# DLRM tower: twelve one-hot tables instead of thirteen, sixty gathers, and table subtractions in two halves

## What was changed

One-hot tables go from thirteen to twelve: table 23 is gathered for all four tiles, so every tile has 15 gathers, 60 in all. Tables 25 and 24 are the two that are looked up in an early and a late half. The low part of every table is subtracted in two halves; from the third table on, each half comes just ahead of the one-hots that it goes with. The end of the program is reordered: in tile 3 the first layer is written block by block, two blocks stand ahead of the transpose of the sums (`turn_sums`), half of the second layer of tile 2 stands behind `turn_fold(3)`, and steps of earlier tiles change places.

```diff
-ONEHOT = [0, 1, 2, 5, 8, 16, 18, 20, 21, 26, 25, 24, 23]
+ONEHOT = [0, 1, 2, 5, 8, 16, 18, 20, 21, 26, 25, 24]
...
-LATE = [EARLY - 1, EARLY]
+LATE = [NO - 2, NO - 1]
-GATHERED = [f for f in range(NF) if f not in ONEHOT] + ONEHOT[EARLY:]
+GATHERED = [f for f in range(NF) if f not in ONEHOT]
...
-def group_slots(t, g):
+def group_slots(g):
...
-    return range(4 * g, min(4 * g + 4, NG if t < HALF_TILES else NG - 1))
+    return range(4 * g, min(4 * g + 4, NG))
...
-    return TILES if o != LATE[0] else HALF_TILES
+    return TILES if o not in LATE else HALF_TILES
...
+def lower_parts(o):
+
+    half = CHUNKS[o] // 2
+    return [slice(0, half), slice(half, CHUNKS[o])]
...
             # TensorE, lookup(o)
+                        lowered = [p.start for p in lower_parts(o)]
+                        if c in lowered:
+                            pe.wait_ge(lo_made, lowered_through(o - 1) + lowered.index(c) + 1)
...
             # TensorE, layer 1 of the last tile
+            def layer1_last(n):
+
+                t = TILES - 1
+                for k in (KT - 1, *range(KT - 1)):
+                    if n == 0 and k == KT - 1:
+                        pe.wait_ge(last_fold_copied, 1)
+                    if n == 0 and k < KT - 1:
+                        pe.wait_ge(fold_copied, t + k + 1)
+                    sum_block(t, n, k)
...
             # TensorE, the order of tiles 2 and 3
             dots_fill(2, 3)
+            turn(3, 1)
             layer2(1, 0)
-            turn(3, 1)
+            turn(3, 2)
+            turn_fold(2)
             layer2(1, 1)
-            turn_fold(2)
-            turn(3, 2)
             layer1(2, 0)
             turn(3, 3)
             dots_fill(3, 0)
...
             dots_fill(3, 2)
             dots_fill(3, 3)
             layer2(2, 0)
+            turn_fold(3)
             layer2(2, 1)
-            turn_fold(3)
+            layer1_last(0)
+            layer1_last(1)
             turn_sums()
-            layer1(3, 0)
-            layer1(3, 1)
+            layer1_last(2)
+            layer1_last(3)
             layer2_last(0)
             layer2_last(1)
...
             # ScalarE, tile 3
             copy_last_fold(3)
+            layer1_last(1)
             copy_sums()
-            layer1(3)
+            layer1_last(3)
             layer2_last()
...
             # VectorE
-                chunks = table_parts(o)[part]
-                dve.wait_ge(hi_made, parts_through(o - 1) + part + 1)
+                chunks = lower_parts(o)[part]
+                dve.wait_ge(hi_made, parts_through(o - 1) + min(part + 1, len(table_parts(o))))
                 nc.vector.tensor_tensor(lo_rows(o, chunks), table_rows(o, chunks),
                                         hi_rows(o, chunks).bitcast(F32), ALU.subtract).then_inc(lo_made, 1)
...
-            for o in range(EARLY):
-                for part, chunks in enumerate(table_parts(o)):
+            for o in range(NO):
+                for part, chunks in enumerate(lower_parts(o)):
                     if o < HALVED:
                         make_onehot(o, chunks)
                         lower_part(o, part)
                     else:
                         lower_part(o, part)
                         make_onehot(o, chunks)
-            lower_part(EARLY, 0)
             make_late_onehot(0)
             make_late_onehot(1)
...
             upper(2)
+            copy_fold(2)
             layer2(1)
-            copy_fold(2)
             layer1(2)
             spread(3)
             upper(3)
             copy_fold(3)
             layer2(2)
-            layer1(3)
+            layer1_last(0)
+            layer1_last(2)
             layer2_last()
```

More of the change, by code:

```diff
@@ L27 @@
 NO = len(ONEHOT)
-EARLY = NO - 1
 HALF_TILES = TILES // 2
 HALF = HALF_TILES * P
-LATE = [EARLY - 1, EARLY]
+LATE = [NO - 2, NO - 1]
 LATE_BASE = [0, CHUNKS[LATE[0]]]
-GATHERED = [f for f in range(NF) if f not in ONEHOT] + ONEHOT[EARLY:]
+GATHERED = [f for f in range(NF) if f not in ONEHOT]
 NG = len(GATHERED)
-SLOT_FEATURE = GATHERED + ONEHOT[:EARLY]
-SLOT = {o: NG + o if o < EARLY else NG - 1 for o in range(NO)}
+SLOT_FEATURE = GATHERED + ONEHOT
 HALVED = 2
@@ L55 @@
 turn.0.0 turn.0.1 turn.0.2 turn.0.3 turn.1.0 turn.1.1
-turn.1.2 turn.1.3 late.0 late.1 turn.2.0 fold.0 turn.2.1 turn.2.2 turn.2.3 fold.1 turn.3.0 turn.3.1 fold.2 turn.3.2 turn.3.3 fold.3
+turn.2.0 turn.1.2 late.0 turn.2.1 turn.1.3 late.1 fold.0 turn.2.2 turn.2.3 fold.1 turn.3.0 turn.3.1
+turn.3.2 fold.2 turn.3.3 fold.3
 """
@@ L84, in table_parts, with lowered_through @@
     return [slice(0, half), slice(half, CHUNKS[o])] if o < HALVED else [slice(0, CHUNKS[o])]
+def lower_parts(o):
+    half = CHUNKS[o] // 2
+    return [slice(0, half), slice(half, CHUNKS[o])]
+def lowered_through(o):
+    return 2 * (o + 1)
 def load_parts(o):
@@ L227, in late_onehot, with late_onehot_after @@
             n = LATE_BASE[i] + c
-            at = n // ONEHOT_CHUNKS * HALF
-            return onehot[0:TP, n % ONEHOT_CHUNKS, at:at + HALF]
+            at = HALF if n < ONEHOT_CHUNKS else 0
+            return onehot[0:TP, (BASE[NO] + n) % ONEHOT_CHUNKS, at:at + HALF]
+        def late_onehot_after(i, c):
+            n = BASE[NO] + LATE_BASE[i] + c
+            over = n - ONEHOT_CHUNKS if n < BASE[NO] + ONEHOT_CHUNKS else n - 2 * ONEHOT_CHUNKS
+            if n < BASE[NO] + ONEHOT_CHUNKS and over >= BASE[LATE[0]]:
+                over -= ONEHOT_CHUNKS
+            return over + 1
         def fold_ps(t, k):
@@ L312, in _ @@
                 if o >= RAW:
-                    sp.wait_ge(lo_made, parts_through(o - RAW + 1))
+                    sp.wait_ge(lo_made, lowered_through(o - RAW + 1))
                 load_table(sp, o)
@@ L348, in _ @@
                 for g in range(GROUPS):
-                    for slot in group_slots(t, g):
+                    for slot in group_slots(g):
                         at = t * NF + SLOT_FEATURE[slot]
@@ L382, in lookup @@
                 for n, (half, part, c) in enumerate(steps):
-                    if c == half.start:
-                        pe.wait_ge(hi_made if part == "hi" else lo_made,
-                                   parts_through(o - 1) + table_parts(o).index(half) + 1)
                     if part == "hi":
+                        if c == half.start:
+                            pe.wait_ge(hi_made, parts_through(o - 1) + table_parts(o).index(half) + 1)
                         pe.wait_ge(onehot_made, BASE[o] + c + 1)
@@ L400, in lookup_late @@
                 pe.wait_ge(hi_made, parts_through(o))
-                pe.wait_ge(lo_made, parts_through(o))
+                pe.wait_ge(lo_made, lowered_through(o))
                 for c in range(CHUNKS[o]):
@@ L423, in turn @@
                 bank = emb_ps[:, n % 2, :]
-                pe.wait_ge(rows_in[t][g], 16 * len(group_slots(t, g)))
-                for i, slot in enumerate(group_slots(t, g)):
+                pe.wait_ge(rows_in[t][g], 16 * len(group_slots(g)))
+                for i, slot in enumerate(group_slots(g)):
                     mm = nc.tensor.transpose(bank[:, i * P:(i + 1) * P],
@@ L432, in dots_fill @@
                 if fill == 0:
-                    pe.wait_ge(lookup_copied, EARLY)
+                    pe.wait_ge(lookup_copied, NO)
                     wait_copied(emb_use["turn", t, GROUPS - 1])
@@ L462, in layer1, with sum_block @@
                     pe.wait_ge(weights_in, 16 * 9)
[L463 to L467, removed]
+                pe.wait_ge(fold_copied, t + 1)
+                if t >= 1 and half == 1:
                     pe.wait_ge(h2_biased, t)
-                ks = [KT - 1, *range(KT - 1)]
                 for n in h1_order(t)[half * M1 // 2:(half + 1) * M1 // 2]:
[L472 to L478, removed]
-                    mm.then_inc(h1_summed, 1)
+                    for k in (KT - 1, *range(KT - 1)):
+                        sum_block(t, n, k)
+            def sum_block(t, n, k):
+                rows_k = P if k < KT - 1 else KL
+                mm = nc.tensor.matmul(h1_ps(t, n), w1_sb[0:rows_k, k, n * P:(n + 1) * P],
+                                      feat_t[0:rows_k, k, t * P:(t + 1) * P],
+                                      start=(k == KT - 1), stop=(k == KT - 2))
+                if k == KT - 2:
+                    mm.then_inc(h1_summed, 1)
+            def layer1_last(n):
+                t = TILES - 1
+                for k in (KT - 1, *range(KT - 1)):
+                    if n == 0 and k == KT - 1:
+                        pe.wait_ge(last_fold_copied, 1)
+                    if n == 0 and k < KT - 1:
+                        pe.wait_ge(fold_copied, t + k + 1)
+                    sum_block(t, n, k)
             def layer2(t, half):
@@ L503, in layer2_last, with layer3_last @@
                 mm.then_inc(h2_summed, 1)
[L505 to L510, removed]
+            def layer3_last(k):
+                pe.wait_ge((h2_done_v, h2_done_s)[k], 1)
```

(74 more changed lines are left out.)

## The computation

```python
e = jnp.stack([tbl_0[ids[:, 0]], ..., tbl_26[ids[:, 26]]], axis=1)   # 512 x 27 x 128
x = jnp.einsum('bfd,bgd->bfg', e, e)[:, tril_i, tril_j]              # 512 x 351
h = jnp.concatenate([x, dense_ctx], axis=1)
h = jnp.maximum(h @ W_top1 + b_top1, 0.0)    # 367 -> 512
h = jnp.maximum(h @ W_top2 + b_top2, 0.0)    # 512 -> 256
y = h @ W_top3                               # 256 -> 1
```

## Where the time went without the edit

| | us |
|---|---|
| time, median of 3 runs | 108.61 (107.75 to 109.51) |
| profiled execution, its own time | 106.72 |
| span of its profile | 105.0 |
| TensorE busy | 96.5 (92%) |
| VectorE busy | 68.7 (65%) |
| GpSimd busy | 66.4 (63%) |
| ScalarE busy | 51.7 (49%) |

### Profiler output for the unedited kernel

The page is one execution under the profiler, slowest core; times in us unless marked ns, Lnnn a source line. Parts: engine busy times, 40 slices in busy tenths (PEclk is TensorE's granted clock), DMA queues, the critical chain, the costliest instruction groups (busy, mean ns, idle before and its releaser), DMA issues.

```text
span 105.0 us, 3459 instructions
## 1 busy us (share of the span) xinstructions
PE 96.5 (92%) x1485; PEld 80.5 (77%) x1485; DVE 68.7 (65%) x175; ACT 51.7 (49%) x75; POOL 66.4 (63%) x68
## 2 busy tenths in 40 slices
PE   4999999999999999999989999899999976884992
PEld 3477888888888888788888989797788865772890
DVE  1399999999999999999999450224630642045120
ACT  3636878766967868879452034225013421210212
POOL 3777778778787787787887777777777740000000
PEclk9999999999999999999999999999999999999999
DMA  2989999999899998311111122121112210000000
GB/s 46 285 294 311 389 386 380 380 392 392 298 347 187 380 277 188 121 32 50 47 34 56 48 58 56 50 56 50 56 59 66 62 50 0 6 6 3 1 6 0
DMA packets 7152, 15.51 MB, mean 148 GB/s; under 512 B 1978, under 2 KB 2750, under 8 KB 7136
## 3 DMA queue, kind: packets, MB, share of 16 engines
q1 hardware_dynamic: 5136, 11.42, 33.1%
q0 software_dynamic: 1856, 3.80, 11.8%
q10 hardware_dynamic: 144, 0.06, 0.3%
HBM read 15.27 MB, written 0.00 MB: 145 GB/s over the span
## 4 chain that ended last, share of the span: by engine, by line
POOL 60%; issue 19%; PE 10%; DMA 4%; DVE 2%; POOLq 1%; ACT 1%; DVEq 0%
POOL rows L351 60%; PE dots_ps L476 3%; PE dots_ps L442 3%; DMA rows<-in_tbl,ids_sb 2%; DMA ids_sb<-in_ids_pt 2%; PE layer_s_ps L476 1%; POOLq L114 1%; PE layer_v_ps L501 1%; PE layer_s_ps L501 1%; DVE dots_t L745 1%; PE emb_ps L457 1%; POOL fold_mask L342 1%; ACT fold L632 0%; DVE feat_t L766 0%; DVE h_w L783 0%
## 5 line engine op out<-in xcount | busy, mean ns | idle before, releaser
L351 POOL DMA_INDIRECT rows<-in_tbl,ids_sb x58 | 64.8, 1117 | 18.5 <-issue 17.2
L391 PE MATMUL dots_ps<-onehot,table_hi 125*128 125x512 f32 (+1 forms) x100 | 37.6, 402 | 0.0
L722 DVE TENSOR_SCALAR onehot<-ids_rel 125x512 fp32r<-125x512 f32 (+1 forms) x100 | 35.4, 423 | 1.6 <-ACT ids_rel L604 1.6
L391 PE MATMUL dots_ps<-onehot,table_lo 125*128 125x512 f32 (+1 forms) x100 | 36.3, 388 | 0.0
L391 PEld LDWEIGHTS dots_ps<-onehot,table_hi 125*128 125x128 f32 x100 | 19.8, 199 | 4.4 <-issue 0.7
L391 PEld LDWEIGHTS dots_ps<-onehot,table_lo 125*128 125x128 f32 x100 | 19.5, 195 | 3.7
L609 ACT COPY emb_t<-dots_ps 128x512 f32<-128x512 f32 (+1 forms) x12 | 13.4, 1117 | 9.6 <-PE dots_ps L391 9.6
L711 DVE TENSOR_TENSOR table_lo<-table,table_hi 125x1024 fp32r<-125x1024 f32 (+2 forms) x15 | 16.7, 1121 | 0.0
L589 ACT CAST table_hi<-table 125x1024 fp32r<-125x1024 f32 (+2 forms) x15 | 15.0, 1003 | 3.1 <-DMA table<-in_tbl_by_p 2.9
L616 ACT COPY emb_t<-emb_ps 128x512 f32<-128x512 f32 (+2 forms) x16 | 9.8, 642 | 13.3 <-PE emb_ps L426 13.3
L745 DVE STREAM_TRANSPOSE dots_t<-dots_ps 128x416 f32<-128x416 f32 x8 | 4.5, 595 | 15.2 <-PE dots_ps L442 15.2
(11 more groups left out here) (56 smaller groups left out, 64.5 us busy)
## 6 DMA issues: line engine op xcount, KB each, us to landing
table<-in_tbl_by_p SPq DMA_DIRECT2D x9, 512.0 KB, 9.6
ids_all<-in_ids_oh SPq DMA_DIRECT2D x10, 256.0 KB, 8.3
table<-in_tbl_by_p SPq DMA_DIRECT2D x3, 640.0 KB, 6.9
w_sb<-in_w SPq DMA_DIRECT2D x2, 512.0 KB
rows<-in_tbl,ids_sb POOLq DMA_INDIRECT x58, 5.6
table<-in_tbl_by_p SPq DMA_DIRECT2D x2, 256.0 KB, 3.0
w_sb<-in_w SPq DMA_DIRECT2D x1, 222.0 KB
w_sb<-in_w SPq DMA_DIRECT2D x1, 128.0 KB
```

Source lines behind the costliest of these rows:

```text
L351: nc.gpsimd.indirect_dma_start(rows[:, t % ROW_TILES, slot, :], None, tables[SLOT_FEATURE[slot]], bass.IndirectOffsetOnAxis(ap=ids_sb[:, a ...
L391: mm = nc.tensor.matmul(bank, rows_c, onehot[0:TP, (BASE[o] + c) % ONEHOT_CHUNKS, 0:early_tiles(o) * P], start=(n == 0), stop=(n == len(st ...
L722: nc.vector.tensor_single_scalar(onehot[0:TP, n % ONEHOT_CHUNKS, cols], ids_rel[0:TP, o % 2, cols], float(c), op=ALU.is_equal).then_inc(on ...
```

## On the chip

Change in run time: -2.7%.

| | before | after |
|---|---|---|
| time, median us | 108.41 (107.75 to 109.51, 4 runs) | 104.10 (103.93 to 104.79, 4 runs) |
| ratio, with 95% interval | | 0.973 (0.967 to 0.979) |
| span of the profile, us | 105.0 | 102.2 |
| last gather starts, us | 84.54 | 82.05 |
| last transposes of gathered rows start, us | 87.15 | 85.52 |

The kernel is faster by 2.7%. In some runs the kernel before is over 1.5% slower than in its fastest, at a slightly lower granted TensorE clock (0.984 against 1.00), and all ratios are formed without such runs, so they are not the quotients of the medians. Two more gathers, and yet the row of gathers ends 2.5 us earlier. The page of the changed kernel: the slices, the chain that ended last, and the costliest GpSimd and subtraction groups.

A forecast was written before the change was run, and what follows sets the result against it. The prediction took GpSimd's row of gathers as the bound. Its terms, +2.5 - 2.5 - 1.1 + 0.3, sum to -0.8 us, up to -2; it took -1.3, hence 107.3 us, range 105.2 to 109.8.

The forecast's parts named there:

- The gathers bound the kernel before: GpSimd's row of gathers sets the end: last starts at 84.54 us, transposes at 87.15 wait for its data.
- Two more gathers cost 2.5 us: On GpSimd's path, two added gathers at 0.94 plus 0.30 us of issue late in the run: +2.5 us.
- The hold: Gathers started inside a VectorE subtraction are held until it ends; halving cuts the loss from about 4.4 to 1.9 us, -2.5.
- upper case: Gain up to -2 us in sum if nearly all holding goes, since the stalls come in step with the tables.
- The lookups should end one to two us earlier: TensorE and VectorE lose work, so lookups end one to two us earlier, but then only wait for the gathers.
- The new order "may cost TensorE some tenths, +0.1": Order around the last transpose group, with tile 2's fold later, may cost TensorE some tenths: +0.1 us.
- The end, -1.1 us: In tile 3, two first-layer blocks go ahead of the transpose of the sums, which waited 1.38 us for VectorE: about -1.1.
- +0.2 for the larger last group: The last group has three transposes instead of two and more to copy: +0.2 us.
- The rival: 20 half subtractions each catch a gather for 0.4 us, 8 us instead of 4.4: about 113.5 us; slower by over 2%: 0.11.

## Looking back

### Why the prediction was right in direction, and which of its steps failed

The kernel became 2.7% faster (ratio 0.973, interval 0.967 to 0.979). The forecast was 107.3 us from 108.61, 1.2% faster, with "within 2%" as the likeliest outcome at 0.61 and "faster by over 2%" at 0.28. On the base of the forecast the ratio gives 105.7 us, inside the range of 105.2 to 109.8; the runs' own median, 104.1, lies below it. That 105.7 is inside is in part luck: the order ahead of the last transposes, which the forecast put at a loss of 0.1 us, gave 2.05 us, more than the whole gain forecast.

**Main cause of the outcome.** Two parts need each other. Halved subtractions stop VectorE from holding GpSimd's gathers, so the last gather starts at 82.05 us instead of 84.54 although there are two more. TensorE then sets the end, and the new order takes its waits away. With the subtractions whole again in the changed kernel, the last gather starts at 86.16 and the ratio is 1.012. With the old order put back and the halves kept, it is 0.994. So the halves are worth 3.9% beside the new order (1.012 against 0.973), 2.2% beside twelve tables in the old order (1.016 against 0.994), and nothing that can be measured in the old kernel with its thirteen (1.001, interval 0.996 to 1.006), where they cost VectorE time in the lookups. The order is worth 2.1% beside halves (0.994 against 0.973), the shorter end included, and 0.4% beside whole subtractions. The swap of the table for two gathers gives about 0.7% beside halves in the old order (1.001 against 0.994, with intervals that touch) and costs 1.6% beside whole subtractions; beside the new order it was not measured alone. These differences are worked out from ratios, without intervals of their own.

**The gathers bound the kernel before: right only as far as it went.** The transposes did wait for gathered rows, but only 1.0 us in all. With the halves alone the last gather started 4.2 us earlier and the span grew from 105.0 to 105.6: behind the gathers stood TensorE and VectorE in a fixed order, almost as late. The prediction noted that those engines lose work and that they would only wait for the gathers; it never asked how little they trailed. In the changed kernel the last gather starts 2.5 us earlier than before, and the last transposes only 1.63 us.

**Two more gathers cost 2.5 us: right as a price, 1.6 in effect.** Table swapped, order and subtractions as before, the last gather started at 86.17 against 84.54, 1.6 us later. Two gathers at 0.94 and 0.30 us are 2.5, but one of six held gathers, the one in the subtraction of the table that was swapped, fell away. The ratio was 1.016.

**The hold: mechanism right, term mis-sized.** The rule in the prediction, that a gather started inside a subtraction ends about 0.82 us after it, held in every held gather of all eight traces (0.81 to 0.83 us). The term was put at 4.4 us falling to 1.9. In the changed kernel two gathers are held, by 0.3 and 0.5 us against 1.02 to 1.04 for their neighbours, so about 0.8 us is left. Between whole and halved subtractions in the changed kernel the last gather moves 4.1 us (86.16 against 82.05), against the 2.5 forecast. The forecast took starts as scattered evenly, and named as its upper case that nearly all holding goes, since the stalls come in step with the tables; that case came. From 15 to 45 us the gathers of the changed kernel that start near a half start 0.2 us ahead of it or 0.15 us before its end (one 0.32), where they lose next to nothing. The Trainium skill, page "SBUF — State Buffer", section "SBUF: two separate sides", states a rule that bears on this: VectorE and GpSimd share a port pair as an exclusive lock, whichever starts first takes it for its whole instruction, and a VectorE instruction with two SBUF inputs takes it only against a GpSimd operation that reads SBUF. The trace agrees where the subtraction starts first: with both halves directly behind one another a gather still got in after the first, ended at 50.74 us and not at about 51.5, and the ratio stayed at 0.974. Where the gather starts first, no block is seen: in the kernel before a gather of 1.09 us started at 20.17 us, and the subtraction 0.19 us behind it took 1.21 us, as long as the others.

**"The lookups should end one to two us earlier": wrong.** They end 0.3 us earlier (first transposes behind them at 53.47 against 53.78). With the table swapped alone that point came at 52.42, 1.4 us earlier, as forecast. But two subtractions of 0.68 us take more than one of 1.20; in the old kernel halves alone moved the point from 53.78 to 54.82. The prediction did not charge this.

**The new order "may cost TensorE some tenths, +0.1": the step that failed.** It gave 2.05 us between the lookups and the last transposes (34.10 us with the order before put back, 32.05 in the changed kernel, both with halves and twelve tables). Read from the traces, TensorE waits 2.2 us there in the old order (0.75 and 0.36 for VectorE's copies of folded features, 0.60 with no releaser in the records, 0.28 for ScalarE, 0.23 for a fold) and 0.5 in the new. The wait of 0.75 stood where VectorE did the second layer of tile 1 ahead of copying the fold of tile 2; the copy now goes first. The prediction saw only that the fold of tile 2 comes later: on TensorE it stands behind one more group of transposes, but ahead of half of tile 1's second layer, and is transposed at 82.82 us instead of 84.21. This term was not sized from rows at all, and no run splits it by single exchanges.

**The end, -1.1 us, and +0.2 for the larger last group: right.** With the transpose of the sums put back ahead of the first layer, TensorE waited 0.99 us there and the span was 103.2 against 102.2 us; the ratio was 0.982 against 0.973, with intervals that overlap. From the last transposes to the dot products behind them it was 1.17 us with three transposes and 0.99 with two.

**The rival, one gather caught by each of 20 half subtractions, 113.5 us:** did not happen; two were caught.

### What to carry to other kernels

Where GpSimd issues gathers beside a busy VectorE, keep long VectorE instructions with two SBUF inputs, as the subtractions here, short: a gather loses about what is left of the one instruction that it starts in, not of the row of them. Charge the cut, too: here it cost VectorE 0.16 us a table of eight chunks. Before crediting a gain on the engine that the chain names, free it in thought and price the next one: here freeing GpSimd alone gave nothing, since TensorE waited for gathered rows only 1.0 us in all and the halves made the lookups end 1.0 us later. A new order has to be priced like any other term, wait by wait, in the listing of the engine that will set the end once the first limit is gone.

### What the runs showed of the hardware

A gather's issue on GpSimd takes 0.94 us while VectorE makes no one-hots and mostly 1.09 us beside one-hots of 512 columns, 1.02 beside those of 256. Started inside a subtraction of 1.20 us it took at most 1.89, inside one of 1.47 us at most 2.16. Started 0.2 us ahead of one it took 1.09, and the subtraction was no longer for it.

After an idle stretch TensorE's clock fell. In the changed kernel with whole subtractions it waited 3.60 us for gathered rows up to 56.17 us; the granted clock stood at 1.00 up to 56 us, then at 0.54 and 0.60 over the next two stretches of 2 us, which is near the lower of its two levels (1.2 of 2.4 GHz), and at 1.00 from 60 us (columns: stretch, its length, then busy time of TensorE, its weight loads, VectorE, ScalarE, GpSimd, then clock, DMA share, GB/s):

```profile
54.00:56.00 2.00, 0.00 (x0) 0.00 (x0) 2.00 (x10) 0.00 (x0) 1.43 (x2) 1.00 0.13 37
56.00:58.00 2.00, 1.83 (x8) 1.57 (x8) 0.25 (x2) 0.67 (x1) 1.65 (x2) 0.54 0.21 59
58.00:60.00 2.00, 2.00 (x130) 1.79 (x129) 0.00 (x0) 0.68 (x1) 1.39 (x3) 0.60 0.14 39
60.00:62.00 2.00, 2.00 (x17) 2.00 (x18) 0.00 (x0) 0.00 (x0) 1.70 (x2) 1.00 0.27 74
```

So a late gather cost more than its wait: eight transposes that take 1.04 us at 53.47 in the changed kernel took 1.94 us here. The Trainium skill, page "TensorE: Matmul & The Clock Gate", section "Part 1: The HAM clock gate", has the rule that TensorE's clock depends on how busy it has been; the trace agrees, 0.54 right behind the wait.
